# Attention in a decoder: value products turned in 32x32 blocks on VectorE, low parts made on GpSimd

**Profile.** How to read it: one execution, slowest core, us unless ns; L and a number is a source line. 1 busy time by engine, 2 the same in 40 slices (tenths; PEclk the granted TensorE clock), 3 DMA queues, 4 the chain that set the end, 5 groups by cost and what they waited for, 6 DMA issues and landing times. The chain is left out here.

```text
span 1303.6 us, 42343 instructions
## 1 busy us (share of the span) xinstructions
PE 1250.7 (96%) x15962; PEld 1099.2 (84%) x15962; DVE 974.7 (75%) x2428; ACT 849.5 (65%) x1755; POOL 332.8 (26%) x450
## 2 busy tenths in 40 slices
PE   8999999899988999999899999999999999899997
PEld 8888888689978999999778888878887876689997
DVE  7788888556665555564798888888888888488885
ACT  4888888455554544554577777767777786365652
POOL 2233232032212221220100000011111111188884
PEclk9999999999998999999999999999999999899999
DMA  7000000041101000000201000000000000000000
GB/s 249 2 3 0 0 1 2 2 128 32 33 9 34 1 0 0 1 2 1 62 16 53 0 0 1 3 18 19 19 17 16 24 11 3 18 17 24 26 33 33
DMA packets 17192, 29.74 MB, mean 23 GB/s; under 512 B 3792, under 2 KB 8016, under 8 KB 16688
## 3 DMA queue, kind: packets, MB, share of 16 engines
q1 hardware_dynamic: 17072, 28.10, 6.6%
HBM read 23.90 MB, written 4.19 MB: 22 GB/s over the span
## 5 line engine op out<-in xcount | busy, mean ns | idle before, releaser
L1111 DVE TENSOR_REDUCE a_row_max<-a_S 128x4 bf16<-128x512 f32 x384 | 247.5, 683 | 26.9 <-PE a_S L1349 13.6
L187 POOL TENSOR_TENSOR all_var_eps<-all_moments,all_ln_eps 128x2 f32<-128x2 f32 x96 | 29.3, 305 | 715.3 <-DVE all_moments L182 707.8
L859 ACT ACTIVATE a_probs<-a_S 128x512 f32<-128x512 f32 x384 | 197.7, 608 | 1.9 <-PE a_S L1407 1.9
L1420 PE MATMUL a_AV<-a_probs,a_v_pad 128*32 128x128 f32 x3072 | 104.6, 277 | 6.9 <-issue 4.0
L864 ACT ACTIVATE a_av_raw<-a_AV 128x512 f32<-128x512 f32 x96 | 57.4, 598 | 70.7 <-PE a_AV L1420 70.7
L1341 PE MATMUL a_S<-a_qm_hi,all_odd_split 32*128 32x256 f32 x1536 | 94.5, 302 | 3.5 <-DVE a_row_max L1111 1.6
L1420 PEld LDWEIGHTS a_AV<-a_probs,a_v_pad 128*32 128x32 f32 x3072 | 78.7, 110 | 21.0 <-issue 6.9
L106 PE MATMUL c_OUT<-all_odd_split,c_h_hi 128*128 128x256 f32 x512 | 94.9, 283 | 0.9 <-DVE all_x_res L2076 0.9
L1341 PEld LDWEIGHTS a_S<-a_qm_hi,all_odd_split 32*128 32x128 f32 x1536 | 68.7, 183 | 24.2 <-issue 12.7
L2198 POOL TENSOR_TENSOR d_scaled_hid<-d_hid,all_odd_weights 128x512 f32<-128x512 f32 x64 | 81.4, 1293 | 7.3 <-ACT d_hid L2230 6.5
L106 PEld LDWEIGHTS c_OUT<-all_odd_split,c_h_hi 128*128 128x128 f32 x512 | 79.7, 189 | 1.0 <-issue 1.0
(11 more groups left out here) (311 smaller groups left out, 3772.2 us busy)
## 6 DMA issues: line engine op xcount, KB each, us to landing
all_cx<-in_ctx_turned SPq DMA_DIRECT2D x32, 256.0 KB, 2.7
out_x<-all_x_res SPq DMA_DIRECT2D x16, 256.0 KB, 2.0
all_x_res<-in_x SPq DMA_DIRECT2D x7, 512.0 KB, 8.1
b_routed_wi<-in_L_ffn_wi_W SPq DMA_DIRECT2D x1, 1024.0 KB, 5.1
b_routed_wo<-in_L_ffn_wo_W SPq DMA_DIRECT2D x1, 1024.0 KB, 8.0
all_even_weights<-in_L_ffn_W_fc SPq DMA_DIRECT2D x1, 1024.0 KB, 5.0
all_even_weights<-in_L_ffn_W_proj SPq DMA_DIRECT2D x1, 1024.0 KB, 6.8
a_a_raw<-in_L_attn_Wqkv SPq DMA_DIRECT2D x3, 256.0 KB, 3.3
```

The costliest lines, as they stand in the source:

```text
L859: act.activation(probs[:, b * NQ + j, :], S2[j][:], ACT.Exp, scale=DH ** -0.5).then_inc(exp_ok, 1)
L1111: dve.tensor_reduce(row_max[:, j, 0:QH], S1[j][:].rearrange("p (h k) -> p h k", h=QH), AXX, ALU.max).then_inc(max_ok, 1)
L1420: last = pe.matmul(AV[32 * h:32 * h + 32, j * P:(j + 1) * P], v_pad[par][:, b, j * QH + h, :], probs[:, b * NQ + j, h * P:(h + 1) * P], st ...
```

**Timings so far.**

| what | value |
|---|---|
| timed runs | 1299.67, 1303.34, 1302.76 us |
| span of the profiled execution | 1303.6 us |
| TensorE busy, mean granted clock | 1250.7 us (96%), 0.987 |
| VectorE, ScalarE, GpSimd busy | 974.7 (75%), 849.5 (65%), 332.8 us (26%) |
| masked low queries on VectorE (L1155), 128x512 | 96 of mean 784 ns |
| low output part on VectorE (L1124), 128x256, in 65 to 200 us | 19 of mean 425 ns |
| raw sums copied by ScalarE (L864), 128x512 | 96 of mean 598 ns |
| high output part on ScalarE (L875), 128x256 | 96 of mean 382 ns |
| copy of the values out of PSUM on VectorE (L1163), 128x512 | 684 ns |
| cross-attention, one group, 930 to 944.3 us | TensorE 14.29, VectorE 12.29, ScalarE 10.53 us busy |

**Task.**

```python
x = x + _L0_attn_ref(_layernorm(x), Wqkv, bqkv, Wout, bout)   # attention, rotated q and k
...                                                           # entangled attention, routed FFN
x = x + _L1_attn_ref(_layernorm(x), W_query, W_key, W_val, W_out)
x = x + _L1_xattn_ref(_layernorm(x), ctx, ctx, mask, ...)     # attention with a mask
...                                                           # ternary FFN

# the core of each of the three
scores = jnp.einsum('bhqd,bhkd->bhqk', q, k) / math.sqrt(Hd)
probs = jax.nn.softmax(scores, axis=-1)
out = jnp.einsum('bhqk,bhkd->bhqd', probs, v)
out = out.transpose(0, 2, 1, 3).reshape(B, L, D)
return out @ Wout + bout
```

**Change tried.** TensorE's `turn` and `turn_back` and ScalarE's `raw_heads` are gone. `weighted_values` writes its result in another column order, VectorE turns it out of PSUM in 32x32 blocks (`turn_values`), inverts and divides as before, and turns it back in 32x32 blocks (`turn_back`); the rows of the output weights are put in the matching order on the host. GpSimd makes the masked low queries (in three operations) and the low output part, which VectorE made. The keys' product and the output product are each issued in two parts at two places.

```diff
 # GpSimd
+            def low_q(w, par):
+                pool.wait_ge(qhi_ok, w + 1)
...
+                pool.tensor_tensor(q_lo[:], q32[:], f32(q_hi[:]), ALU.subtract).then_inc(qlo_ok, 1)
...
+                for v in range(HV):
+                    pool.tensor_scalar(qm_lo[par][:, :, :, v, :], by_seq(q_lo), head_mask[:, v:v + 1], None, ALU.mult).then_inc(qmlo_ok, 1)
+            def out_low(B, b):
+                pool.wait_ge(ohi_ok, B + 1)
+                pool.tensor_tensor(o_lo[:, b], o_cols[b][:], f32(o_hi[:, b]), ALU.subtract).then_inc(olo_ok, 1)
             def half(G, b, parity):
+                if b == 0 and inside(G + 1):
+                    low_q(G + 1, 1 - parity)
+                if b == 0 and inside(G - 1):
+                    out_low((G - 1) * PAIR + 1, 1)
+                if b == 1 and inside(G):
+                    out_low(G * PAIR, 0)
                 if b == 0 and inside(G) and at(G)[0].vo_bias:
                     add_bias(G)
                 if rope and b == 1 and inside(G + 1):
                     low_k(G + 1, 1 - parity)
...
 # ScalarE
-            def raw_heads(B):
-                act.wait_ge(av_full, B * NQ + NQ)
-                at_least(act, turned, B)
-                act.activation(av_raw[:], AV[:], ACT.Copy).then_inc(raw_ok, 1)
...
-                act.activation(o_hi[:, b], heads(), ACT.Copy).then_inc(ohi_ok, 1)
+                act.activation(o_hi[:, b], o_cols[b][:], ACT.Copy).then_inc(ohi_ok, 1)
...
 # VectorE
+            def turn_values(B):
+                dve.wait_ge(av_full, B * NQ + NQ)
+                dve.transpose(av_rows[:].rearrange("p h e -> p (h e)"), AV[:]).then_inc(av_turned, 1)
+            def turn_back(B, b):
+                dve.wait_ge(divided, B + 1)
+                at_least(dve, olo_ok, B - 1)
+                dve.transpose(o_cols[b][:].rearrange("p c t -> p (c t)"),
+                              o_rows[:].rearrange("p h e -> p (h e)")).then_inc(back, 1)
-            def out_low(B, b):
...
-            def low_q(w, par, v):
...
             def maxima(G, b, B, seq):
                 if inside(G):
                     max_step(G, b, 0)
                 if not isinstance(B, int) or 0 <= B < N * PAIR:
-                    out_low(B, seq)
+                    turn_back(B, seq)
                 if inside(G):
                     max_step(G, b, 1)
                     max_step(G, b, 2)
...
 # TensorE
-                at_least(pe, olo_ok, G * PAIR + b)
+                at_least(pe, divided, G * PAIR + b)
...
-            def turn(B):
-                pe.wait_ge(raw_ok, B + 1)
-                for r in range(NQ):
-                    last = pe.transpose(AV[:, r * P:(r + 1) * P], av_raw[:, r * P:(r + 1) * P], ident[:])
-                last.then_inc(turned, 1)
-            def turn_back(B):
-                pe.wait_ge(otok_ok, B + 1)
-                for c in range(KC):
-                    last = pe.transpose(...)
...
             def second_half(G, parity):
...
                 piece(G, 4)
+                if inside(G - 1):
+                    output(G - 1, 0)
                 if inside(G):
                     shift_scores(G, 1)
...
                 if inside(G - 1):
-                    output(G - 1)
+                    output(G - 1, 1)
+                if inside(G + 2):
+                    keys(G + 2, parity, 0)
                 if inside(G + 1):
                     maximum_scores(G + 1, 0)
-                if inside(G):
-                    turn_back(G * PAIR)
                 piece(G, 6)
                 if inside(G + 2):
-                    keys(G + 2, parity)
+                    keys(G + 2, parity, 1)
```

More of the change, by code:

```diff
@@ L655, in attention_stage @@
     q_hi = sb("q_hi", [P, KC, TOK], F32R)
+    q_lo = sb("q_lo", [P, KC, TOK])
+    qlo_ok = sem("qlo_ok")
     km = sb("km", [P, KC, PAIR, HV, P], F32R)
@@ L666, in attention_stage @@
     max_rows = sb("max_rows", [P, P], BF16)
-    av_raw = sb("av_raw", [P, NQ * P])
-    inv_den = sb("inv_den", [P, H, 1])
-    o_tok = sb("o_tok", [P, H, DH])
+    av_rows = sb("av_rows", [P, H, 2 * DH])
+    o_rows = sb("o_rows", [P, H, DH])
+    o_cols = [sb(f"o_cols{i}", [P, KC, P]) for i in range(PAIR)]
     o_hi = spare.sb([P, PAIR, KC, P], F32R)
@@ L704, in attention_stage @@
     s1_full, max_ok, s2_full, exp_ok, av_full = (sem(n) for n in ("s1_full", "max_ok", "s2_full", "exp_ok", "av_full"))
-    raw_ok, turned, inv_ok, otok_ok, back, ohi_ok, olo_ok = (
-        sem(n) for n in ("raw_ok", "turned", "inv_ok", "otok_ok", "back", "ohi_ok", "olo_ok"))
+    av_turned, inv_ok, divided, back, ohi_ok, olo_ok = (
+        sem(n) for n in ("av_turned", "inv_ok", "divided", "back", "ohi_ok", "olo_ok"))
     k_free = k_taken if rope else klo_ok
@@ L754, in step, with denominators, values_of @@
         return (G * PAIR + b) * NQ + j
-    def heads():
-        return AV[:, 0:D].rearrange("p (c t) -> p c t", c=KC)
+    def denominators():
+        return AV[:, 0:H].rearrange("p (h e) -> p h e", e=1)
+    def values_of(j):
+        return AV[:].rearrange("p (c n i q) -> p c n i q", c=KC, n=NR, i=NQ // KC)[:, j // KC, :, j % KC, :]
     def per_head(bank, e):
@@ L822, in low_k @@
                 pool.tensor_tensor(k_lo[par][:], k32[:], f32(k_hi[par][:]), ALU.subtract).then_inc(klo_ok, 1)
-            def half(G, b, parity):
+            def low_q(w, par):
+                pool.wait_ge(qhi_ok, w + 1)
+                at_least(pool, qmlo_ok, w * HV)
+                at_least(pool, s2_full, (w - 1) * STEPS)
+                pool.tensor_tensor(q_lo[:], q32[:], f32(q_hi[:]), ALU.subtract).then_inc(qlo_ok, 1)
+                pool.wait_ge(zeroed, 2)
+                pool.wait_ge(qlo_ok, w + 1)
+                for v in range(HV):
[3 more added lines that the diff above has]
+                pool.tensor_tensor(o_lo[:, b], o_cols[b][:], f32(o_hi[:, b]), ALU.subtract).then_inc(olo_ok, 1)
+            def half(G, b, parity):
+                if b == 0 and inside(G + 1):
[4 more added lines that the diff above has]
+                    out_low(G * PAIR, 0)
                 if b == 0 and inside(G) and at(G)[0].vo_bias:
@@ L897, in high_k @@
             def high_k(w, par):
-                act.wait_ge(k_taken if rope else k_full, w + 1)
+                act.wait_ge(*((k_taken, w + 1) if rope else (k_full, (w + 1) * KC)))
                 at_least(act, s2_full, (w - 1) * STEPS)
@@ L945, in first_half @@
                 odd = 1 - parity
-                if inside(G - 1):
-                    raw_heads((G - 1) * PAIR + 1)
                 piece(G, 0)
@@ L978, in first_half @@
                         high_q(G + 1)
+                piece(G, 1)
                 if inside(G - 1):
                     out_high((G - 1) * PAIR + 1, G - 1, 1)
-                piece(G, 1)
                 if inside(G + 1) and takes_v(G + 1) and not at_first(G, -1):
@@ L995, in second_half @@
                 odd = 1 - parity
-                if inside(G):
-                    raw_heads(G * PAIR)
                 piece(G, 4)
@@ L1009, in second_half @@
                     high_k(G + 1, odd)
+                piece(G, 5)
                 if inside(G):
                     out_high(G * PAIR, G, 0)
-                piece(G, 5)
                 piece(G, 6)
@@ L1112, in max_step, with invert, divide @@
                                   AXX, ALU.max).then_inc(max_ok, 1)
[L1114 to L1118, removed]
-                dve.wait_ge(inv_ok, B + 1)
-                dve.tensor_tensor(o_tok[:], rows[:, :, 0:DH], inv_den[:].to_broadcast([P, H, DH]), ALU.mult).then_inc(otok_ok, 1)
-            def out_low(B, b):
-                dve.wait_ge(ohi_ok, B + 1)
-                dve.tensor_tensor(o_lo[:, b], heads(), f32(o_hi[:, b]), ALU.subtract).then_inc(olo_ok, 1)
+            def turn_values(B):
+                dve.wait_ge(av_full, B * NQ + NQ)
+                dve.transpose(av_rows[:].rearrange("p h e -> p (h e)"), AV[:]).then_inc(av_turned, 1)
+            def invert(B):
+                dve.wait_ge(av_turned, B + 1)
+                dve.reciprocal(denominators(), av_rows[:, :, DH:DH + 1]).then_inc(inv_ok, 1)
+            def divide(B):
+                dve.wait_ge(inv_ok, B + 1)
+                dve.tensor_tensor(o_rows[:], av_rows[:, :, 0:DH], denominators().to_broadcast([P, H, DH]),
+                                  ALU.mult).then_inc(divided, 1)
+            def turn_back(B, b):
[3 more added lines that the diff above has]
+                              o_rows[:].rearrange("p h e -> p (h e)")).then_inc(back, 1)
             def scaled(dst, wt, bank, first_col, taken):
@@ L1144, in scaled_key @@
             def scaled_key(w):
-                dve.wait_ge(k_full, w + 1)
+                dve.wait_ge(k_full, (w + 1) * KC)
                 at_least(dve, klo_ok, w)
@@ L1217, in first_half @@
                     max_step(G, 0, NQ - 1)
+                if inside(G - 1):
+                    turn_values((G - 1) * PAIR + 1)
                 piece(G, 0)
@@ L1222, in first_half @@
```

(79 more changed lines are left out.)

**Forecast.** TensorE was taken to bound the kernel where the change acts. From 1303 us, 27 us gained in 32 groups and 3 us lost in 16 first-layer groups gave about 1279 us; the prediction was 1277 us, range 1252 to 1298.

**After the run.** The edit cost 19.2% of the run time.

The changed kernel takes 1552.41 us (1551.86 to 1555.44), the kernel before 1303.05 us in the same comparison: 1.192 times as long, with an interval of 1.190 to 1.194. The forecast was 1277 us, faster.

The account below looks back on a forecast made before the run.

Parts of the forecast that it names:

- TensorE bounds the kernel and loses about 1.2 us of work a group: First and second layers: TensorE almost always busy; removing its turns saves 1.2 us a group, 58 us over 48 groups.
- a block turn costs VectorE what other reads of the same width cost: VectorE: block turns run at the rate of other 512-column reads (0.68 us), an estimated 2.2 us added a group.
- in the first layer the low keys wait behind the low output part and the turn back, and `scores` waits 1.5 us for them: First layer: a chain of about 3.8 us before `scores`, TensorE work of about 2.3 us to fill it, some 1.5 us waiting.
- the 1.2 us set against it: First layer: 1.2 us of TensorE work removed a group, against some 1.5 us of waiting; 16 groups lose about 3 us.
- the masked low queries cost nothing once they are on GpSimd, so that the second and third layers gain 27 us: VectorE loses two masked low queries, about 0.75 us each; 32 groups at 0.85 us gain 27 us.
- VectorE stays near 12 us and a third of TensorE's gain goes into waits for the maxima: Second and third layers: VectorE near 12 us, TensorE some 13; a third lost to late row maxima, leaving 0.85 us a group.
- Three slips in the sum: Forecast arithmetic: 16 first-layer groups lose about 3 us, 32 others gain 27 us, sum about 1279 us, predicted 1277 us.
- The way to the other side that was named, slow block turns and a VectorE slowed by GpSimd: All layers: block turns take twice the estimate, VectorE needs over 14.5 us a group, about 1320 us; slower by over 0.3%: 0.11.

**Why the prediction was wrong.**

The main cause of the loss: the masked low queries, moved from VectorE to GpSimd, became a serial stretch of 4.5 us (one operation of 1.29 us and two of 1.59) between the high query and two things that TensorE needs in the same group. One is the only copy of the query, which the next query's taking overwrites, and `output` cannot write its bank before that taking. The other is a low output part that stands behind the masked queries in GpSimd's order. With the masked low queries alone put back on VectorE the changed kernel fell from 1552.4 to 1351.1 us. With them left on GpSimd, but the query held in two copies and the low output part put first, it fell to 1356.0 us; the two copies alone gave 1434.3 us. And the kernel before, with this one part added, rose from 1303.9 to 1450.0 us. The second cause, in the first layer alone, is the low keys behind the low output part on GpSimd: with the masked low queries on VectorE, putting the low keys first took 1351.1 us down to 1314.4 us.

The trace of the kernel before has what such a move had to be held against. There the last to read the old query is ScalarE's high query, and the next taking follows on VectorE (timelines, first layer):

```profile
130.63 0.62 ACT L888 ACTIVATE a_q_hi<-a_q 128x512 fp32r<-128x512 f32 x1
132.90 0.86 DVE L1129 SCALAR_TENSOR_TENSOR a_q<-a_FA,all_odd_weights 128x256 f32<-128x256 f32 x2
```

From the end of the one at 131.25 to the start of the other there are 1.65 us. A stretch of 4.5 us put between them cannot fit; with this part added to the kernel before, TensorE waited 2.47 us before `output`, for that taking.

Point by point:

- That TensorE bounds the kernel and loses about 1.2 us of work a group: right in kind, a little high. With the masked low queries on VectorE and the low keys first, TensorE was busy 13.37 us in a first-layer group, where it had been 14.29, and 14.81 in a third-layer group, where it had been 15.65.
- That a block turn costs VectorE what other reads of the same width cost: right, 0.70 us for 128x512 and 0.435 us for 128x256. The Trainium skill, "Vector Engine (DVE) Microarchitecture Reference", section 3.8, says that a 32x32 transpose is pipelined to sustain one element per cycle and lane; the trace agrees in that a turned column costs no more than another: 256 more columns cost 267 ns in the turns (one out of PSUM, one in SBUF), and 259 ns from the low output part (425 ns) to the copy of the values (684 ns) in the kernel before.
- That in the first layer the low keys wait behind the low output part and the turn back, and `scores` waits 1.5 us for them: the mechanism was right. The wait was 2.1 us in the changed kernel and 1.9 us with the low queries back on VectorE. Its price was mis-sized: forecast were 1.5 us a group, but with the low keys put ahead of the low output part the layer ended 40 us earlier, so 2.5 us a group. The rest beside the wait goes with the clock: TensorE was busy 14.55 us in a group with that wait, at a granted clock of 0.90, and 13.37 us in one without it, at 1.00. Nor did the 1.2 us set against it come: without the wait, the layer ended level with before (275.3 against 276.0 us).
- That the masked low queries cost nothing once they are on GpSimd, so that the second and third layers gain 27 us: this is the step that failed. The forecast took two masked queries off VectorE's sum and gave GpSimd no sum and no deadline for them. Instead the last exponentials of the third layer started 249 us later than before. By the end of the first layer 100 us of that had come (first product of the next stage at 376.5 us, 276.0 before): 61 us of it went with the masked low queries put back on VectorE (315.1), 40 us with the low keys put first as well (275.3). The other 149 us came in the second and third layers, since the two stages in between ran as before. There, too, TensorE waits for the query's taking. In the third layer VectorE takes it, as in the first, and the wait is 3.88 us in the group looked at. In the second ScalarE does, once GpSimd has made the masked low queries at 954.21 us, and TensorE's wait of 2.59 us ends with that (the profile names GpSimd's next operation, which this part of `output` does not need; timelines of ScalarE and TensorE, changed kernel):

```profile
954.29 0.60 ACT L906 ACTIVATE a_q<-a_FA 128x512 f32<-128x512 f32 x1 [3.67 <-issue]
955.03 1.44 PE L106 MATMUL a_FA<-all_even_split,all_odd_split 128*128 128x256 f32 x6 [2.59 <-POOL all_odd_split L845]
```

- That in those layers VectorE stays near 12 us and a third of TensorE's gain goes into waits for the maxima, which leaves 0.85 us a group: near for the second layer, wrong for the third. With the masked low queries on GpSimd, the query in two copies and the low output part first, one group of each takes (windows):

```profile
812.55:826.05 13.50, 13.20 (x214) 11.07 (x214) 11.90 (x28) 10.06 (x21) 6.74 (x9) 1.00 0.00 0
1013.70:1029.64 15.94, 14.89 (x278) 11.55 (x278) 12.97 (x31) 10.70 (x23) 7.83 (x10) 1.00 0.06 16
```

  The second layer's group is 0.65 us shorter than before, with VectorE at 11.90 us. The third layer's is as long as before (15.94 against 15.86 us), with VectorE at 12.97 us. Such a group held 13.49 us of VectorE's work before the change; the 12.29 us given for one were of a stretch 1.6 us shorter.
- Three slips in the sum are small beside the 249 us: 16 groups that lose 0.3 us lose 4.8 us and not 3; two thirds of 1.2 us are 0.8 us a group, 26 us and not 27; and the time given was 1277 us where the sum gave 1279.
- The way to the other side that was named, slow block turns and a VectorE slowed by GpSimd, did not occur: the turns took 702 and 435 ns, the maxima 674 ns on average, 683 before, and VectorE was busy 970.1 us in all, 974.7 before. Single operations did get slower: the row normalisation (128x256), in one of its two forms, took 653 ns in the third layer, 408 before.

The waiting cost more than its length. The same first-layer group of the changed kernel, cut at the 4.35 us wait (windows; the last but two column is the granted clock):

```profile
135.84:137.00 1.16, 1.15 (x29) 0.88 (x25) 0.99 (x2) 0.18 (x1) 1.10 (x1) 1.00 0.00 0
137.00:141.34 4.34, 0.00 (x1) 0.04 (x1) 1.03 (x4) 0.89 (x2) 4.23 (x4) 0.78 0.00 0
141.34:144.90 3.56, 3.56 (x29) 3.14 (x30) 1.16 (x7) 1.30 (x3) 0.63 (x1) 0.50 0.00 0
144.90:147.60 2.70, 2.70 (x21) 2.25 (x20) 1.37 (x3) 1.28 (x3) 0.00 (x0) 0.75 0.00 0
147.60:151.70 4.10, 2.04 (x58) 1.63 (x57) 3.79 (x9) 2.62 (x5) 3.06 (x6) 1.00 0.00 0
```

TensorE is idle, then works 3.56 us at half speed (the 1.2 GHz level), and is back at full speed only by 147.6. The six matmuls of `output` took 1.62 us there and 0.95 us in the run with two copies. GpSimd is busy 4.23 of the 4.34 us of the wait.

What stays of the loss: with the low queries on VectorE and the low keys first, 11 us over the kernel before, although TensorE has 0.9 us less to do in a first-layer group. In steady groups TensorE's waits of 0.3 to 0.8 us are put down to VectorE, which now has the turns between the maxima and ahead of the query's taking. So in the first layer the gain went into waits for the next engine, and the layer ends level with before. The second layer gains 1.5 us (227.8 against 229.3 us from its first copy of the row maxima to its last), and the third loses 10 us (253.0 against 243.0 us), most of it at its end: in its last ten halves a half takes 8.6 us against 7.9 before. That the turns cause this is not shown, and which VectorE operation sets it was not tried.

**What to carry to other kernels.**

Work that leaves a full engine needs two figures where it arrives: how long it takes there, and by when its result, and the buffers that it reads, are needed. An engine that is idle three quarters of the time can still be too late: here 4.5 us in its fixed order, between a buffer's filling and its reuse and ahead of another result that TensorE needed, cost 201 us, though the trace before showed 1.65 us of room there. A second copy of 2 KB per partition and one swapped pair of operations gave 196 us back. When operations are moved to an engine, put those with the nearest deadline first in its order, and list for each single buffer who must have read it before it is written again.

**What the runs showed of the hardware that was not expected.**

GpSimd's multiplication by a mask column, 128x512 from f32 to fp32r, took 1.59 us, longer than its difference of two tiles of that size (1.29 us), though it reads one tile only. VectorE makes the whole masked low query, product and difference, in one operation of 0.74 us (mean of 96 with the low queries back on it); on GpSimd the two of a group took 4.5 us instead of 1.5 us. The Trainium skill, "GPSIMD Engine Reference", section 3.1, has an addition of two fp32 tiles 1.96 times as slow on GpSimd as on VectorE; the trace comes near it for the difference of two tiles (1289 ns against 685 ns for VectorE's difference of two 128x512 tiles in the routed stage, 1.88 times). Why the masking is slower still was not tried.

Operations of VectorE and GpSimd that run side by side can both be slower. In the first layer of the kernel before, two masked low queries on VectorE (at 140.66 us) ran beside GpSimd's addition of the bias (at 140.74 us): they took 2.24 us together, where two in the second layer, with no such addition, take 1.49 us, and the addition took 1.61 us, where it takes 1.09 us in the changed kernel. No run here tries which pairs of operations do this.
